# Three exponential units of an attention kernel shared between ScalarE and VectorE

**Trace summary.** How to read it: one execution, slowest core, us unless ns; L and a number is a source line. 1 busy time by engine, 2 the same in 40 slices (tenths; PEclk the granted TensorE clock), 3 DMA queues, 4 the chain that set the end, 5 groups by cost and what they waited for, 6 DMA issues and landing times.

```text
span 513.4 us, 8561 instructions; the slowest of 8 cores (511.6 to 513.4 us)
## 1 busy us (share of the span) xinstructions
PE 398.5 (78%) x3365; PEld 155.1 (30%) x3365; DVE 456.7 (89%) x567; ACT 479.7 (93%) x393; POOL 78.7 (15%) x104
## 2 busy tenths in 40 slices
PE   6999899787677897767768977767776666667896
PEld 4556434222222242212212322222221211112553
DVE  6888799999998989989988899999869899998765
ACT  4767999999999999999999999999999999999485
POOL 4015000012201120111110301021104030221200
PEclk9998599899999999999999999999999999999998
DMA  6000000000000000000000000000000000000001
GB/s 170 3 0 1 2 1 1 1 1 0 1 1 1 1 3 0 1 1 0 1 1 1 0 2 1 2 0 1 0 1 1 0 2 1 0 1 2 2 2 41
DMA packets 1912, 3.25 MB, mean 6 GB/s; under 512 B 208, under 2 KB 1488, under 8 KB 1872
## 3 DMA queue, kind: packets, MB, share of 16 engines
q1 hardware_dynamic: 1872, 2.71, 1.9%
HBM read 2.18 MB, written 0.52 MB: 5 GB/s over the span
## 4 chain that ended last, share of the span: by engine, by line
ACT 56%; issue 20%; PE 13%; ACTq 6%; DVE 4%; DMA 1%; POOL 1%; SPq 0%; DVEq 0%
ACT ex L1320 55%; ACTq L1292 6%; PE ffn_psum_a L579 1%; PE ffn_psum_c L579 1%; PE ffn_psum_a L557 1%; PE ffn_psum_a L427 1%; PE ffn_psum_c L588 1%; PE ffn_psum_a L588 1%; PE ffn_psum_a L337 1%; DMA x<-in_x_dram 1%; PE ffn_psum_c L557 1%; PE ffn_psum_a L607 1%; PE ffn_psum_c L607 1%; PE ffn_psum_c L598 1%; PE att_psum L1429 1%
## 5 line engine op out<-in xcount | busy, mean ns | idle before, releaser
L1320 ACT ACTIVATE ex<-st 128x2048 f32<-128x2048 f32 x230 | 414.5, 1902 | 0.2 <-PE att_psum L1429 0.2
L1429 PE MATMUL att_psum<-ex,v_now 128*32 128x512 f32 x2016 | 242.4, 604 | 96.5 <-ACT ex L1320 96.1
L1429 PEld LDWEIGHTS att_psum<-ex,v_now 128*32 128x32 f32 x2016 | 54.0, 110 | 241.2 <-ACT ex L1320 157.8
L1243 POOL TENSOR_TENSOR weighted<-weighted 128x512 f32<-128x512 f32 (+1 forms) x30 | 32.8, 1093 | 328.6 <-DVE ex L1596 182.0
L1596 DVE SCALAR_TENSOR_TENSOR ex<-ex,frac 128x2048 f32<-128x2048 f32 x21 | 49.0, 2332 | 0.3
L1589 DVE SCALAR_TENSOR_TENSOR frac<-frac,bits 128x2048 f32<-128x2048 f32 x21 | 48.2, 2295 | 0.4
L1585 DVE SCALAR_TENSOR_TENSOR ex<-frac 128x2048 f32<-128x2048 f32 x21 | 47.8, 2276 | 0.1
L1608 DVE STREAM_TRANSPOSE turned<-att_psum 128x512 f32<-128x512 f32 x63 | 43.8, 703 | 1.9 <-PE att_psum L1429 1.8
L1549 DVE COPY st<-att_psum 128x1024 f32<-128x1024 f32 x28 | 33.2, 1218 | 10.1 <-PE att_psum L449 10.1
L1535 DVE TENSOR_REDUCE peak<-att_psum 128x4 f32<-128x1024 f32 x28 | 33.3, 1218 | 3.5 <-PE att_psum L435 3.5
L1577 DVE TENSOR_SCALAR bits<-st,chan_bits 128x2048 uint32<-128x2048 f32 x21 | 27.4, 1302 | 0.7
(11 more groups left out here) (195 smaller groups left out, 429.7 us busy)
## 6 DMA issues: line engine op xcount, KB each, us to landing
groups<-in_groups_dram SPq DMA_DIRECT2D x1, 656.0 KB, 8.2
x<-in_x_dram SPq DMA_DIRECT2D x4, 128.0 KB, 3.8
out_dram<-x SPq DMA_DIRECT2D x4, 128.0 KB, 1.7
early<-in_early_dram SPq DMA_DIRECT2D x1, 392.0 KB, 5.8
late<-in_late_dram SPq DMA_DIRECT2D x1, 320.0 KB, 8.5
params<-in_params_dram SPq DMA_DIRECT2D x1, 167.0 KB, 4.1
params<-in_params_dram SPq DMA_DIRECT2D x1, 82.5 KB, 4.3
```

The lines of the kernel that those rows point to most:

```text
L1243: nc.gpsimd.tensor_tensor(weighted[:, 0:w], weighted[:, 0:w], weighted[:, w:2 * w], ALU.add).then_inc(halved, 1)
L1320: nc.scalar.activation(to.rearrange("p b k q -> p (b k q)"), rows.rearrange("p b k q -> p (b k q)"), ACT.Exp, scale=scale).then_inc(exp_do ...
L1429: ins = nc.tensor.matmul(psum[STRIP * b:STRIP * (b + 1), bank, :], v_now[:, b, kc, h * HPP + jj, :], ex[:, slots[0]:slots[1] + 1:slots[1] ...
```

**Starting point.**

| what | value |
|---|---|
| time, median of 3 runs | 515.34 us (515.01 to 516.57) |
| the profiled execution's own time | 515.18 us |
| its span, slowest core | 513.4 us |
| spans of the 8 cores | 511.6 to 513.4 us |
| ScalarE busy | 479.7 us (93%) |
| VectorE busy | 456.7 us (89%) |
| TensorE busy | 398.5 us (78%) |
| ScalarE's share of the chain that ended last | 56% (line 1320: 55%) |
| full units on ScalarE, line 1320 | 230 of 1902 ns, 0.2 us idle before them in all |
| a full unit on VectorE, its six passes | 1302, 1254, 2276, 2295, 1272 and 2332 ns |

**Computes.**

```python
def wl_step(acc, wl):                       # 16 channels
    cpm, iw = wl
    m = cpm[None, :, None, None]
    Qw = Q * m
    Kw = K * m
    scores = jnp.einsum('bhqd,bhkd->bhqk', Qw, Kw) * SCALE
    scores = scores * jnp.cos(KERR * scores * scores)
    attn = jax.nn.softmax(scores, axis=-1)
    out = jnp.einsum('bhqk,bhkd->bhqd', attn, V)
    return (acc + out * iw, None)
```

**Patch.** Three cells become shared: cell 16 of bodies 1 and 2 and cell 4 of body 3 (the last; bodies are counted from 0). In a shared cell ScalarE computes the second unit for batches 0 and 1 only (128x1024), and VectorE runs its six passes for batches 2 and 3 only. The number of cells whose second unit is wholly on VectorE stays 21, and their places shift in bodies 1, 2 and 3. For a shared cell TensorE reads batches 0 and 1 of the second unit from ScalarE's slot and batches 2 and 3 from VectorE's, with the power term for batches 2 and 3 alone.

```diff
--- before.py
+++ after.py
@@ -889,7 +889,8 @@
 
 
 PASSES, LEAD = "IMQWEe", (7, 7, 6, 5, 4, 3)
-OFFLOADED = ((8, 14, 20, 26, 30), (6, 14, 20, 26, 30), (6, 14, 18, 24, 30), (6, 12, 16, 20, 24, 28))
+OFFLOADED = ((8, 14, 20, 26, 30), (6, 12, 16, 20, 26, 30), (6, 12, 16, 20, 26, 30), (4, 8, 12, 16, 20, 24, 28))
+SHARED = ((1, 16), (2, 16), (3, 4))
 SLOTS, VEC_SLOTS = 6, 2
 
 
@@ -899,13 +900,19 @@
             for name, lead in zip(PASSES, LEAD) if max(cell - lead, 0) == c]
 
 
+def batches_of(i, c):
+
+    return slice(BPQ // 2 if (i, c) in SHARED else 0, BPQ)
+
+
 def vec_units_before(i):
 
     return sum(len(body) for body in OFFLOADED[:i])
 
 
 
-TURNS = [(i, c) for i in range(BODIES) for c in range(CELLS) for _ in range(1 if c in OFFLOADED[i] else 2)]
+TURNS = [(i, c) for i in range(BODIES) for c in range(CELLS) 
+         for _ in range(1 if c in OFFLOADED[i] and (i, c) not in SHARED else 2)]
 
 
 def units_through(i, c):
@@ -1316,7 +1323,11 @@
                     if turn >= SLOTS:
                         body, read = TURNS[turn - SLOTS]
                         act.wait_ge(cell_done, body * CELLS + (read + 1))
-                    if turn < len(TURNS) - 1:
+                    if (i, c) in SHARED and turn % SLOTS == slots_of(i, c)[1]:
+                        nc.scalar.activation(to[:, 0:BPQ // 2].rearrange("p b k q -> p (b k q)"),
+                                             rows[:, 0:BPQ // 2].rearrange("p b k q -> p (b k q)"), ACT.Exp,
+                                             scale=scale).then_inc(exp_done, 1)
+                    elif turn < len(TURNS) - 1:
                         nc.scalar.activation(to.rearrange("p b k q -> p (b k q)"),
                                              rows.rearrange("p b k q -> p (b k q)"), ACT.Exp,
                                              scale=scale).then_inc(exp_done, 1)
@@ -1417,6 +1428,7 @@
                         unit = vec_units_before(i) + OFFLOADED[i].index(c)
                         pe.wait_ge(vec_exp_done, unit + 1)
                         slots.append(SLOTS + unit % VEC_SLOTS)
+                        by_vector = range(BPQ)[batches_of(i, c)]
                     group = i * WL + c // HPP
 
                     if jj == 0 and group >= 4:
@@ -1426,15 +1438,16 @@
                     bank = PV + (c // HPP) % 4
                     for kc in range(2):
                         for b in range(BPQ):
+                            second = slots[-1] if offloaded and b in by_vector else slots[1]
                             ins = nc.tensor.matmul(psum[STRIP * b:STRIP * (b + 1), bank, :],
                                                    v_now[:, b, kc, h * HPP + jj, :],
-                                                   ex[:, slots[0]:slots[1] + 1:slots[1] - slots[0], b, kc, :],
+                                                   ex[:, slots[0]:second + 1:second - slots[0], b, kc, :],
                                                    start=(jj == 0 and kc == 0), stop=(jj == 1 and kc == 1))
                     if offloaded:
 
                         power = bits[unit % VEC_SLOTS][:].bitcast(F32).rearrange("p (b k q) -> p b k q", b=BPQ, k=2)
                         for kc in range(2):
-                            for b in range(BPQ):
+                            for b in by_vector:
                                 ins = nc.tensor.matmul(psum[STRIP * b:STRIP * (b + 1), bank, SEQ:2 * SEQ],
                                                        v_const[:, b, kc, h, :], power[:, b, kc, :],
                                                        start=False, stop=False, skip_group_check=True)
@@ -1561,9 +1574,11 @@
 
                     c, unit = OFFLOADED[i][order], vec_units_before(i) + order
                     n, h = unit * (len(PASSES) - 1), c // PAIR_CELLS
-                    whole, part_of = bits[unit % VEC_SLOTS], frac
-                    e = ex[:, SLOTS + unit % VEC_SLOTS].rearrange("p b k q -> p (b k q)")
-                    power, m = whole[:].bitcast(F32), part_of[:].bitcast(F32)
+                    some = batches_of(i, c)
+                    columns = slice(some.start * BANK, BPQ * BANK)
+                    whole, part_of = bits[unit % VEC_SLOTS][:, columns], frac[:, columns]
+                    e = ex[:, SLOTS + unit % VEC_SLOTS, some].rearrange("p b k q -> p (b k q)")
+                    power, m = whole.bitcast(F32), part_of.bitcast(F32)
                     if name == "I":
                         scored = place("st", (1, BPQ - 1), i == 0, i == BODIES - 1) + 1 if h else 0
                         dve.wait_ge(work_used, bursts_before(i) + scored)
@@ -1574,11 +1589,11 @@
                             dve.wait_ge(cell_done, body * CELLS + cell + 1)
                         w = 2 * ((c % PAIR_CELLS) // HPP) + 1
                         factor = s.chan_bits[:, bass.ds(i * (HPG * WL) + (h * HPP + c % HPP) * WL + w, 1)]
-                        nc.vector.tensor_scalar(whole[:], st[:, h, c % HPP].rearrange("p b q -> p (b q)"), factor,
+                        nc.vector.tensor_scalar(whole, st[:, h, c % HPP, some].rearrange("p b q -> p (b q)"), factor,
                                                 float(EXP_TOP), ALU.mult, ALU.add).then_inc(pass_done, 1)
                     elif name == "M":
                         dve.wait_ge(pass_done, n + 1)
-                        nc.vector.tensor_scalar(part_of[:], whole[:], MANTISSA, ONE_BITS, ALU.bitwise_and,
+                        nc.vector.tensor_scalar(part_of, whole, MANTISSA, ONE_BITS, ALU.bitwise_and,
                                                 ALU.bitwise_or).then_inc(pass_done, 1)
                     elif name == "Q":
                         dve.wait_ge(pass_done, n + 2)
@@ -1590,7 +1605,7 @@
                                                        op1=ALU.mult).then_inc(pass_done, 1)
                     elif name == "E":
                         dve.wait_ge(pass_done, n + 4)
-                        nc.vector.tensor_scalar(whole[:], whole[:], EXPONENT, None, ALU.bitwise_and).then_inc(pass_done, 1)
+                        nc.vector.tensor_scalar(whole, whole, EXPONENT, None, ALU.bitwise_and).then_inc(pass_done, 1)
                     else:
                         dve.wait_ge(pass_done, n + 5)
                         nc.vector.scalar_tensor_tensor(out=e, in0=e, scalar=QQ, in1=m, op0=ALU.add,
```

**Predicted.** ScalarE was taken to set the time through the four bodies, provided VectorE delivers in time. Three half units of 0.86 us save 2.6 us: 515.3 - 2.6 = 512.8 us, range 511.6 to 515.4 us.

**Outcome.** The kernel needs nearly the same time, 0.17% more.

The kernel became slightly slower, by 0.2%. Median times are 516.4 us with the change and 515.25 us before (19 runs of each); the ratio is 1.0017 with a 95% interval of 1.001 to 1.0024. The medians and ratios leave no room for the forecast gain of 2.5 us. A few runs in which a whole die ran at a lower clock are left out of the ratios.

What follows compares the result with a forecast made beforehand.

Steps and rivals of the forecast that it cites:

- ScalarE saves 0.86 us for each shared cell, 2.6 us in all: ScalarE, four bodies: a half unit takes 1045 ns against 1902 ns, so three shared cells shorten the path by 2.6 us.
- Half a unit costs VectorE about 5.4 us: VectorE, bodies 1, 2 and 3: six passes of a full unit take 10.7 us, so each body gains about 5.4 us.
- VectorE has on average just the room: VectorE, bodies 1 to 3: idle 7.5, 6.8 and 10.0 us before, so the work fits at about 97% busy.
- In bodies 1 and 2 the units come in time: Counted in body 2 from cell 8: VectorE needs 34 us to end cell 20's unit, against 43 us of ScalarE.
- forecast margin of 8 to 9 us: Body 2 with the new places: how early VectorE would end cell 20's unit, with ScalarE's 22.5 units taken as 43 us.
- 6 us of margin for the unit of cell 18 before: Body 2 before the change: VectorE ends that unit at 325.2 us, some 6 us early against ScalarE's 19 units, 36 us.
- In the last body a lag isn't worked off, but there are 4 us or more of margin at its start: Last body: a unit every 4 cells, 13.3 us of ScalarE against about as much of VectorE; 4 us spare at the start.
- TensorE is not the limit: TensorE, shared cells: four more short matmuls in each, claimed not to limit the kernel.
- The strongest way to the other side: From cell 8 of each body VectorE lags 5.4 us, TensorE waits, ScalarE stops 2 to 3 us: 517.5 us; slower 0.11.

**Why the prediction was wrong.**

The attention runs in four bodies of 32 cells, and TensorE works through the cells in order. In a shared cell VectorE takes half of an exponential unit from ScalarE; bodies 1 and 2 and the last body, 3, have one such cell each. The main cause of the measured outcome: in the last body VectorE, not ScalarE, sets the end once it has half a unit more. With the shared cells of bodies 1 and 2 alone the kernel took 513.5 us (1.7 us less than before); with the shared cell of the last body alone it took 517.92 us (2.7 us more). With all three, but one full unit of the last body handed back to ScalarE, it took 514.33 us, against 516.4 us for the change.

Point by point:

- *ScalarE saves 0.86 us for each shared cell, 2.6 us in all.* Right. The last exponential ended 3.0 us earlier on the slowest cores of the profiled executions (472.69 against 475.69 us) and 2.7 us earlier by the medians of the eight cores, 1.67 us earlier with two shared cells and 1.0 us with one. Half a unit takes more than half the time: 1045 ns against 1902 ns leaves a fixed part of 2 x 1045 - 1902 = 188 ns. The Trainium skill, "ScalarE: Activation LUTs", section "What ACT_TABLE_LOAD costs", gives 186 ns plus 0.833 ns for each element for an ACTIVATE with immediate scale and bias; the trace agrees.
- *Half a unit costs VectorE about 5.4 us.* Nearly right: the six half passes took 740, 694, 1222, 1221, 667 and 1223 ns in the mean, 5.8 us.
- *VectorE has on average just the room.* Right as an average (97.0 us busy of 100 in the last body), and of no use: the average doesn't say what has to be done by the end.
- *In bodies 1 and 2 the units come in time.* Right in the outcome. The forecast margin of 8 to 9 us for the unit of cell 20 in body 2 was too large. The unit ended at 330.12 us and TensorE began the cell at 333.75 us, 3.6 us later. VectorE's own stretch was as counted (33.4 us against 34), but it took v 2.3 us after TensorE began cell 8, and 22.5 units of ScalarE were priced at 1.90 us each. 1902 ns is how long one lasts; they overlap at their ends and follow each other every 1.80 us, so 22.5 of them are 40.5 us and not 43. The same working gave 6 us of margin for the unit of cell 18 before, where the trace before has 2.7 us (ended 325.25 us, cell begun at about 327.95 us).
- *In the last body a lag isn't worked off, but there are 4 us or more of margin at its start.* This is the step that failed. For the cells the margin was not there: with 1.80 us for each of ScalarE's units, the 7 units between two of VectorE's are 12.6 us and not the 13.3 us of the forecast, and the last four units came late, so that TensorE waited 1.03, 0.27, 3.02 and 2.35 us for them. ScalarE didn't stop for that, and with one full unit handed back the 3.02 us wait was still there in a kernel of 514.33 us.

  What cost time was a deadline that the forecast left out: behind its last unit VectorE still transposes, weights and sums all outputs, and the second feed-forward block waits for that. From about 377 us to there VectorE had waits of 0.89, 2.19 and 1.82 us before, 4.9 us in all, and half a unit wants 5.8 us. Those waits and that work stood in the trace of before. On the slowest cores ScalarE's end came 3.0 us forward, for which VectorE had to reach the sum ahead of its last transposes 1.2 us earlier than before (3.0 less the wait of 1.8 us); it reached it 1.1 us later (474.35 against 473.23 us). The last transpose came forward by 0.7 us (477.80 against 478.48 us), so 2.3 of the 3.0 us were gone by then. By the medians of the eight cores the last exponential came 2.7 us forward and the last transpose 0.3 us.
- *TensorE is not the limit.* True for its work, and it missed the clock. TensorE has 8 matmuls whose results are discarded, and before they filled the gap up to the transposed output. With ScalarE done 3.0 us earlier and VectorE only 0.7 us, the gap grew by 2.3 us. The granted clock fell to 0.50 (1.2 GHz) behind it on the slowest core, and the 13 discarded matmuls behind the output took 5.67 us instead of 3.26 us. This turned the last 0.7 us of gain into a first ACTIVATE of the next block that is 2.0 us later; about 1 us of that was won back in the block, and the slowest span ended 1.0 us later. Two runs that changed only the number of these matmuls show it: with the 8 removed from the kernel before, 516.77 us instead of 515.22 us, and five cores with a low clock; with 10 more added to the change, no core below 0.9 in the tail and 515.62 us. So with the clock kept the change still gains nothing: the clock is the smaller part of the loss, VectorE's work the larger.
- *The strongest way to the other side: TensorE waits for VectorE's units and stops ScalarE's slots, 517.5 us.* The right engine, the wrong place. TensorE did wait for VectorE's units in the last body, by up to 3.0 us, but ScalarE's slots held: it waited 0.6 us in all before its full units, none of it in that body. The loss came behind the last exponential.

The time is that of the slowest of eight cores, so one core that is late and also loses its clock is enough. In the profiled execution of the change the five cores that kept the clock in the tail had spans of 512.0 to 513.7 us; the three that lost it had 512.3, 512.8 and 514.4 us, the last being the slowest.

**What to carry to other kernels.**

When work is moved to a second engine that is 90% busy, count its deadlines, the last one above all: what that engine must still do behind the bottleneck's last instruction, and how long it waits there before the change. Those waits are the room for more work in the last stage (4.9 us here, of which 1.8 us just before the end, for 5.8 us of new passes), and not its idle share on average, while the same shift in earlier stages can be worth its full price (1.7 us for two shared cells). To price a stretch by a busy engine, take the spacing of its instructions (1.80 us here) and not the duration of one (1.90 us). Fillers, matmuls with discarded results that keep TensorE's clock up, are counted for one gap; whoever changes the length of the gap has to count them again.

**What the runs showed of the hardware.**

A stand-still of TensorE of only 1.8 to 2.4 us, with the granted clock at 0.96 to 1.00 on every core from 470 to 474 us, was followed by a low granted clock on some cores (0.50 to 0.67 over 478 to 482 us with the change) and not on others: 3 of 8 with the change, 3 of 8 with the shared cell of the last body alone, 5 of 8 in the kernel before without its fillers, 0 of 8 in the kernel before, in the change with more fillers, in the change with one unit handed back, and with the shared cells of bodies 1 and 2 alone. With the change, cores 2, 3 and 5 had the same 2.4 us wait as core 1, the slowest, and kept 1.00, while cores 0 and 7 lost it behind waits of 1.8 us. So the length of the wait alone doesn't say which core loses its clock, but with eight cores and the slowest counted, it came to 1.5 us in the median when only the fillers were taken out. Why one core keeps its clock and its neighbour loses it was not tested. The same happened earlier, where it cost nothing: behind TensorE's wait of 3.02 us that ended at 452.38 us the granted clock of the slowest core was 0.70 from 452 to 456 us, and ScalarE ran on without a stop.

Windows of the tail in the slowest core with the change (stretch, length, busy of TensorE, weight load, VectorE, ScalarE and GpSimd; the granted clock is the third number from the right):

```profile
474.00:478.00 4.00, 1.57 (x11) 0.97 (x9) 3.45 (x11) 0.53 (x2) 0.00 (x0) 0.93 0.00 0
478.00:482.00 4.00, 4.00 (x23) 3.19 (x24) 2.85 (x12) 0.00 (x0) 1.20 (x4) 0.50 0.02 4
482.00:486.00 4.00, 3.65 (x13) 2.68 (x13) 3.21 (x16) 0.84 (x4) 2.61 (x5) 0.71 0.00 0
```

TensorE counts as busy for all of 478 to 482 us, yet it got through 23 matmuls where the kernel before got through 30 in 3.90 busy us: busy time of TensorE is read only with the clock beside it.
